# Attention with a feed-forward block: four heads side by side in the weighing, and alternating rounds

## What was changed

A group of four heads is now one unit. Its pairs run key tile by key tile, and within one through the four heads (64 pairs). The four column tiles of a weighing hold the four heads, each with its complete sum over all key tiles. So the copy, turning and division come once in four heads, without the reduction. A group has 32 rounds of two score pairs. The odd rounds from 3 on are followed by the weighing of one pair of key tiles (eight matmuls); the last one falls after round 1 of the next group, and the turning after its round 2. Eleven of the even rounds are followed by a piece: 44 places a chunk for the same 40 pieces. Keys are loaded for four heads and a quarter of the keys at a time, in eight transfers in place of six, with the same bytes in all.

```diff
-HEADS = G * H
-PAIRS = TILES // 2
+Q_HEADS = 4
+Q_GROUPS = H // Q_HEADS
+GROUPS = G * Q_GROUPS
+STEPS = TILES // 2
+PAIRS = STEPS * Q_HEADS
 S_RING, P_RING, K_RING = 3, 8, 4
...
+SIZES = [2] * 32
+ENDS = [sum(SIZES[:r + 1]) for r in range(len(SIZES))]
+STARTS = [0] + ENDS[:-1]
+LAST_ROUND, TURN_ROUND = 1, 2
+UNITS = [2 if r % 2 and r > 2 else 0 for r in range(len(SIZES))]
+WEIGHED = [sum(UNITS[:r + 1]) for r in range(len(SIZES))]
+PLACE_ROUND = (4, 6, 8, 10, 12, 16, 18, 20, 22, 26, 28)
+SLOTS = len(PLACE_ROUND)
+TURN_ATT, PROJECT, TURN_Z2, UP, DOWN = 0, 2, 9, 11, 28
...
-                def weigh(m):
-                    hh, d = divmod(m, 4)
-                    if d == 0:
-                        pe.wait_ge(sums_cleared, 1) if hh == 0 else pe.wait_ge(quarters_added, hh)
-                    pe.wait_ge(exps_done, 4 * m + 4)
-                    for i in range(4):
-                        for b in range(2):
-                            q, tile = (2 * i + b) % 4, 4 * d + i + PAIRS * b
-                            last = pe.matmul(ps_sums[32 * q:32 * q + E1, :], values[:, tile, hh % H, :],
-                                             probs[(4 * m + i) % P_RING][:, b, :],
-                                             start=(d == 0 and i < 2), stop=(d == 3 and i >= 2))
-                        if i % 2:
-                            last.then_inc(units_done, 1)
-
...
+                def weigh(gg, unit):
+                    j, b = divmod(unit, 2)
+                    if unit == 0:
+                        pe.wait_ge(sums_cleared, 1) if gg == 0 else pe.wait_ge(group_done, gg)
+                    if b == 0:
+                        pe.wait_ge(exps_done, gg * PAIRS + Q_HEADS * (j + 1))
+                    for hq in range(Q_HEADS):
+                        n = gg * PAIRS + Q_HEADS * j + hq
+                        last = pe.matmul(ps_sums[32 * hq:32 * hq + E1, :], values[:, j + STEPS * b, (gg % Q_GROUPS) * Q_HEADS + hq, :],
+                                         probs[n % P_RING][:, b, :], start=(unit == 0), stop=(unit == 2 * STEPS - 1))
+                    if b == 1:
+                        last.then_inc(steps_done, 1)
...
-                for hh in range(HEADS):
-                    c, h = divmod(hh, H)
-                    for d in range(4):
-                        scores(hh, 4 * d)
-                        scores(hh, 4 * d + 1)
-                        if d == 1 and hh > 0:
-                            turn_sums(hh - 1)
-                        scores(hh, 4 * d + 2)
-                        if c > 0 and d != 1:
-                            out_piece(c - 1, slot_of(h, d))
-                        scores(hh, 4 * d + 3)
-                        if hh > 0 or d > 0:
-                            weigh(4 * hh + d - 1)
...
+                for gg in range(GROUPS):
+                    c, group = divmod(gg, Q_GROUPS)
+                    for r in range(len(SIZES)):
+                        for p in range(STARTS[r], ENDS[r]):
+                            scores(gg, p)
+                        if r == LAST_ROUND and gg > 0:
+                            for unit in range(WEIGHED[-1], 2 * STEPS):
+                                weigh(gg - 1, unit)
+                        if r == TURN_ROUND and gg > 0:
+                            turn_sums(gg - 1)
+                        for unit in range(WEIGHED[r] - UNITS[r], WEIGHED[r]):
+                            weigh(gg, unit)
+                        if r in PLACE_ROUND and c > 0:
+                            out_piece(c - 1, group * SLOTS + PLACE_ROUND.index(r))
...
                     dve.wait_ge(sums_turned, gg + 1)
...
+                    dve.reciprocal(inverse, turned[:, :, :, E]).then_inc(inverse_ready, 1)
+                    dve.wait_ge(inverse_ready, gg + 1)
...
+                    dve.tensor_tensor(att[:, :, cols].rearrange("p t (h e) -> p t h e", h=Q_HEADS), turned[:, :, :, 0:E],
+                                      inverse.unsqueeze(3).broadcast_to([P, GT, Q_HEADS, E]), ALU.mult).then_inc(group_done, 1)
```

More of the change, by code:

```diff
@@ L27 @@
 REACH = 120.0
-HEADS = G * H
-PAIRS = TILES // 2
+Q_HEADS = 4
[3 more added lines that the diff above has]
+PAIRS = STEPS * Q_HEADS
 S_RING, P_RING, K_RING = 3, 8, 4
-Q_GROUPS, Q_HEADS = 4, H // 4
-FILL_K, FILL_Q = 16 * 6, 16 * 8
+K_STEPS = STEPS // 4
+K_PAIRS = K_STEPS * Q_HEADS
+FILL_K, FILL_Q = 16 * 8, 16 * 10
 RSQRT_STEPS = 12
+SIZES = [2] * 32
[7 more added lines that the diff above has]
+TURN_ATT, PROJECT, TURN_Z2, UP, DOWN = 0, 2, 9, 11, 28
 class Scope:
@@ L95, in adaln_layer @@
         values = sb("values", [P, TILES, H, E1])
-        keys = sb("keys", [P, K_RING, HALF], F16)
+        keys = sb("keys", [P, K_RING, Q_HEADS, K_STEPS * P], F16)
         asks = sb("asks", [P, H, BANK], F16)
@@ L192, in _ @@
                 for b in range(2):
-                    pool.memset(keys[64 * b + 32:64 * b + 64, :, :], -float(1 << KAPPA_BITS)).then_inc(kappa_set, 1)
+                    pool.memset(keys[64 * b + 32:64 * b + 64, :, :, :], -float(1 << KAPPA_BITS)).then_inc(kappa_set, 1)
                     pool.wait_ge(kappa_set, b + 1)
@@ L385, in adaln_layer, with load_keys @@
             "shift_set", "shift_turned", "split_step", "shift_stored"))
-        def load_keys(eng, hh):
-            h, slot = hh % H, hh % K_RING
+        def load_keys(eng, part):
+            group, quarter = divmod(part, 4)
+            head, slot = (group % Q_GROUPS) * Q_HEADS, part % K_RING
             for b in range(2):
[L391 to L395, removed]
+                first = b * HALF + quarter * K_STEPS * P
+                by_head = parts_dram[:, head * E:(head + Q_HEADS) * E, first:first + K_STEPS * P].rearrange("s (h e) n -> s e h n", e=E)
+                rows = keys[64 * b:64 * b + 64, slot, :, :]
+                eng.dma_start(rows[0:E], by_head[0]).then_inc(k_in[slot], 16)
+                eng.dma_start(rows[E:2 * E], by_head[0]).then_inc(k_in[slot], 16)
+                eng.dma_start(rows[2 * E:3 * E], by_head[1]).then_inc(k_in[slot], 16)
+                eng.dma_start(rows[3 * E:3 * E + KEEP], by_head[1, 0:KEEP]).then_inc(k_in[slot], 16)
         def load_asks(eng, c, group):
@@ L550, in adaln_layer @@
         sums_sb = a.take("sums_sb", BANK)
-        inverse = a.take("inverse", GT)
-        whole = a.take("whole", GT * E1).rearrange("p (t e) -> p t e", t=GT)
+        inverse = a.take("inverse", GT * Q_HEADS).rearrange("p (t h) -> p t h", t=GT)
         st2 = a.take("st2", GT * 6).rearrange("p (t s) -> p t s", t=GT)
@@ L556, in adaln_layer @@
         rsqrt_work2 = a.take("rsqrt_work2", 3 * GT).rearrange("p (s t) -> p s t", s=3)
[L558 to L561, removed]
+        (sums_cleared, scores_ready, exps_done, steps_done, sums_copied, sums_turned, inverse_ready,
+         group_done) = (sem(n) for n in (
+             "sums_cleared", "scores_ready", "exps_done", "steps_done", "sums_copied", "sums_turned",
+             "inverse_ready", "group_done"))
         (xn_in, xb_ready, att_turned, af_ready, proj_mm, x1_ready, n_stats, n_mom, n_rstd, z1_ready, scaled, hid_ready,
@@ L574, in wide @@
             return v.unsqueeze(1).broadcast_to([P, GT, D])
-        def slot_of(h, d):
-            return None if d == 1 else 3 * h + (0, None, 1, 2)[d]
         def load_x(eng, o):
@@ L591, in _ @@
                 load_shifts(sp, 0, 0)
+                load_keys(sp, 2)
+                load_keys(sp, 3)
                 for group in range(1, Q_GROUPS):
-                    load_keys(sp, group + 1) if group + 1 < K_RING else None
                     load_asks(sp, 0, group)
@@ L606, in _ @@
                 load_x(sp, 0)
-                for hh in range(HEADS):
-                    c, h = divmod(hh, H)
[L609 to L615, removed]
+                for part in range(4 * GROUPS):
+                    sp.wait_ge(scores_ready, K_PAIRS * (part + 1))
+                    if part + K_RING < 4 * GROUPS:
+                        load_keys(sp, part + K_RING)
+                    c, within = divmod(part, 4 * Q_GROUPS)
+                    if within % 4 == 3 and c + 1 < G:
+                        load_asks(sp, c + 1, within // 4)
+                        load_shifts(sp, c + 1, within // 4)
+                    if within == 0 and c > 1:
                         sp.wait_ge(y_ready, 2 * (c - 2) + 2)
                         store_y(sp, c - 2, 1)
-                    if h == 8 and c > 0:
+                    if within == 8 and c > 0:
                         sp.wait_ge(x1_ready, 2 * c)
                         load_x(sp, c)
-                    if h == 13 and c > 0:
+                    if within == 14 and c > 0:
                         sp.wait_ge(y_ready, 2 * (c - 1) + 1)
@@ L653, in tanh @@
                     act.activation(half_tanh[:, f % 2, :], half_in[:, f % 2, :], ACT.Tanh).then_inc(tanh_done, 1)
[L655 to L659, removed]
+                tanh_after = {}
+                for f in range(FT):
```

(200 more changed lines are left out.)

## What the kernel has to compute

```python
h = layernorm(x) * (1 + ca) + sa
q = einsum('bnhd,hed->bnhe', heads(h), Wq)
scores = einsum('bnhe,bmhe->bhnm', q, q) / NORM
y = einsum('bhnm,bmhe->bnhe', softmax(scores), q).reshape(B, N, D) @ Wp.T + bp
x = x + ga * y
h = layernorm(x) * (1 + cb) + sb
hf = layernorm(h) * ln_gamma + ln_beta
z = silu(hf @ w1 + fc1_bias) @ w2 + fc2_bias          # 256 -> 1024 -> 256
out = x + gb * (h + 0.5 * z)
```

## The kernel as it stood

| | |
|---|---|
| median of three runs | 2234.79 us |
| the profiled execution | 2229.72 us, its span 2227.4 us, mean granted TensorE clock 0.979 |
| TensorE busy | 2010.8 us, 90% |
| ScalarE busy | 1990.1 us, 89% |
| VectorE busy | 541.6 us, 24% |
| chain that ended last | PE 66%, ACT 15%, DVE 8%, issue 5% |
| exponentials (L664) | 2048, 1918.6 us busy, 101.5 us idle before them, 90.5 of it released by scores L688 |
| weighing (L700) | 8192 instructions, 988.3 us busy |
| tanh (L653) | 56, mean 631 ns |
| DMA | 66572 packets, 107.45 MB, 16.2% of 16 engines' span |

### Profiler output for the unedited kernel

The page is one execution under the profiler, slowest core; times in us unless marked ns, Lnnn a source line. Parts: engine busy times, 40 slices in busy tenths (PEclk is TensorE's granted clock), DMA queues, the critical chain, the costliest instruction groups (busy, mean ns, idle before and its releaser), DMA issues.

```text
span 2227.4 us, 34350 instructions
## 1 busy us (share of the span) xinstructions
PE 2010.8 (90%) x14087; PEld 598.4 (27%) x14087; DVE 541.6 (24%) x1289; ACT 1990.1 (89%) x2161; POOL 91.6 (4%) x42
## 2 busy tenths in 40 slices
PE   5578889899999999899998999999998999989995
PEld 3312222222322223222322223222332223222233
DVE  7513101421124211421014211322014211232113
ACT  2489999999998999999998999989998999989980
POOL 2000000100001000100001000000001000010001
PEclk9889999999999999999999999999999999999997
DMA  3251111111111111112111111111111111111000
GB/s 124 80 169 47 47 44 41 45 40 43 46 50 40 47 47 45 49 28 56 43 52 38 45 50 39 46 40 54 39 55 38 40 44 51 44 33 42 28 10 10
DMA packets 66572, 107.45 MB, mean 48 GB/s; under 512 B 15344, under 2 KB 49776, under 8 KB 66160
## 3 DMA queue, kind: packets, MB, share of 16 engines
q1 hardware_dynamic: 66416, 105.26, 16.2%
HBM read 96.56 MB, written 8.65 MB: 47 GB/s over the span
## 4 chain that ended last, share of the span: by engine, by line
PE 66%; ACT 15%; DVE 8%; issue 5%; DMA 0%; ACTq 0%; SPq 0%; DVEq 0%
PE attend_sums L700 34%; PE attend_scores L688 16%; ACT attend_probs L664 14%; PE attend_out L733 5%; PE attend_out L728 5%; DVE attend_sums_sb L818 3%; PE attend_sums L709 3%; PE attend_out L719 1%; ACT attend_half_tanh L653 1%; DVE attend_rsqrt_work L73 1%; DVE attend_rs L68 1%; PE attend_scores L728 1%; PE attend_scores L733 1%; DVE attend_st L847 1%; DVE z L873 0%
## 5 line engine op out<-in xcount | busy, mean ns | idle before, releaser
L664 ACT ACTIVATE attend_probs<-attend_scores 128x1024 f32<-128x1024 f32 x2048 | 1918.6, 1033 | 101.5 <-PE attend_scores L688 90.5
L700 PE MATMUL attend_sums<-attend_probs,values 128*17 128x512 f32 x8192 | 988.3, 600 | 0.2 <-ACT attend_probs L664 0.2
L688 PE MATMUL attend_scores<-asks,keys 64*128 64x512 f16 x4096 | 648.8, 384 | 85.3 <-ACT attend_probs L664 71.0
L688 PEld LDWEIGHTS attend_scores<-asks,keys 64*128 64x128 f16 x4096 | 151.6, 93 | 838.0 <-ACT attend_probs L664 681.8
L700 PEld LDWEIGHTS attend_sums<-attend_probs,values 128*17 128x17 f32 x8192 | 189.5, 97 | 467.2 <-issue 413.5
L818 DVE COPY attend_sums_sb<-attend_sums 128x512 f32<-128x512 f32 x128 | 88.5, 691 | 869.1 <-PE attend_sums L700 869.1
L733 PE MATMUL attend_out<-w,hidden 128*128 128x256 f32 x448 | 126.6, 405 | 0.0
L728 PE MATMUL attend_out<-attend_ffn_in,w 128*128 128x512 f32 x224 | 126.0, 645 | 0.0
L883 DVE TENSOR_SCALAR attend_half_in<-attend_out,b_col 128x512 f32<-128x512 f32 x56 | 42.0, 751 | 336.5 <-PE attend_out L728 336.5
L709 PE MATMUL attend_sums<-ident,attend_sums_sb 128*128 128x128 f32 x512 | 83.9, 286 | 35.3 <-DVE attend_sums_sb L818 35.3
L733 PEld LDWEIGHTS attend_out<-w,hidden 128*128 128x128 f32 x448 | 75.9, 189 | 45.1 <-issue 39.3
(11 more groups left out here) (130 smaller groups left out, 604.2 us busy)
## 6 DMA issues: line engine op xcount, KB each, us to landing
keys<-parts_dram SPq DMA_DIRECT2D x256, 128.0 KB
keys<-parts_dram SPq DMA_DIRECT2D x256, 64.0 KB
keys<-parts_dram SPq DMA_DIRECT2D x256, 56.0 KB
asks<-parts_dram SPq DMA_DIRECT2D x192, 64.0 KB
start_x_in<-L_attn_x SPq DMA_DIRECT2D x8, 512.0 KB, 6.3
parts_dram<-start_q_parts SPq DMA_DIRECT2D x16, 256.0 KB, 2.5
attend_x_now<-L_attn_x SPq DMA_DIRECT2D x8, 512.0 KB, 7.5
out<-attend_base SPq DMA_DIRECT2D x16, 256.0 KB, 5.8
```

What stands on the lines that cost most here:

```text
L664: act.activation(probs[n % P_RING], ps_scores[:, 2 * slot:2 * slot + 2, :], ACT.Exp, scale=scale)\
L688: last = pe.matmul(ps_scores[:, 2 * (n % S_RING) + b, :], keys[rows, hh % K_RING, j * P:(j + 1) * P], asks[rows, h, :], start=True, stop=True)
L700: last = pe.matmul(ps_sums[32 * q:32 * q + E1, :], values[:, tile, hh % H, :], probs[(4 * m + i) % P_RING][:, b, :], start=(d == 0 and i < ...
```

## Forecast, written ahead of the run

TensorE was taken to set the pace with pieces, ScalarE without. Gains of 2.6 and 4 us a chunk, less about 1 us and a few tenths of stall, net 5 us, over 7 chunks 35 us: 2199 us, range 2172 to 2228.

## Measured

The kernel now needs 2.7% less time.

The changed kernel takes 2172.68 us (median of four runs, 2170.7 to 2174.11), the kernel before in the same comparison 2233.44 us. The ratio is 0.9727, 95% interval 0.971 to 0.9744: 61 us less.

The account below looks back on a forecast made before the run.

Parts of the forecast that it names:

- TensorE sets the pace with pieces, ScalarE without: Rows 1 stretch: a quarter with a piece takes TensorE 3.98 us; without one, ScalarE's four exponentials take about 3.70.
- Fewer turnings of sums, 2.6 us a chunk: In each chunk, three of every four turnings go; twelve quarters fall from 3.92 to about 3.70 us, 2.6 us.
- The first chunk, which was forecast to stay: The first chunk, bound by ScalarE, was to keep its time, as were start and tail.
- A few tenths: At the group's border the first weighing waits for the division, costing a few tenths of a us.
- The forecast of 5 us net: Gain left in each of 7 chunks with pieces after the new stalls: 5 us, 35 us in all.
- Tanhs and the lead: Tanhs once in two piece rounds balance ScalarE and TensorE; empty rounds let TensorE get ahead: 4 us a chunk.
- About 1 us of new stall from the norms: VectorE's norms must fit between the pieces of rounds 16 and 26, some 19 us: about 1 us stall a chunk.
- The other side: Norm chain and division wait stall TensorE 5 us and 4 x 1 us a chunk: about 2252 us; slower: 0.10.

## Looking back

### Why the prediction was right in direction and too small

The prediction was 2199 us with a range from 2172 to 2228; 2172.68 us was measured, at the very end of the range. The gain was 61 us where 36 had been forecast.

**The main cause, in two parts.** The first part, 25.7 us net, is the end of a stall in the old order. In each of seven chunks TensorE waited 2.87 us for z2, the result of VectorE's second norm. Behind six of these waits its granted clock fell; in one of the longest cases it was 0.52 over 5 us, and a weighing took 3.61 us in place of 1.91. Four exponentials took 8.26 us there on average, in place of 3.67. With the second norm begun sooner and nothing else changed, the kernel before took 2198.21 us in place of 2231.56: 33.4 us. The changed order keeps a shorter wait of 1.53 us with the clock at 1.00, which costs 7.7 us (2165.02 us when the pieces that need z2 come one place later). The second part, and the larger, is the regrouping itself, 33.2 us between the two orders when neither stalls (28.6 in seven chunks and 2.0 in the first by the traces). The equal rounds of two score pairs are 9.5 us of it (2182.2 us with rounds of three and one); what the four heads side by side and the new places of the pieces share of the rest was not run apart.

**TensorE sets the pace with pieces, ScalarE without: right.** A pair of rounds with a piece takes 3.97 us in the changed kernel, 3.98 was forecast from the old quarter. Without a piece four exponentials take 3.67.

**Fewer turnings of sums, 2.6 us a chunk: about right.** A quarter with a turning took 3.92 us and an empty pair of rounds takes 3.67, so twelve of them give 3.0 us. Heads 12 to 15, which have no tanh in either order, went from 63.37 to 62.66 us: before, twelve distances of 3.98 and four of 3.92; after, eleven of 3.98, four of 3.67 and one of 4.19. About 0.3 us of this is a piece that moved to another group. The first chunk, which was forecast to stay, gained 2.0 us (241.0 to 239.0).

**"A few tenths" for the wait on the one division of four heads: too small.** The distance with the turning is 4.19 us in place of 3.92, as the first weighing waits 0.27 us for the division (8.4 us in 31 waits). That is 1.1 us a chunk over four borders. The forecast of 5 us net leaves about 0.6 for it.

**Tanhs and the lead, 4 us a chunk by estimate: too large.** In the first linear layer two pairs of rounds with one tanh take 4.15 + 3.80 = 7.95 us, 8.03 was forecast. Heads 8 to 11 gained 1.54 us, twice what heads 12 to 15 did. But the whole of the regrouping is 252.8 - 248.7 = 4.1 us a chunk; with the 1.1 us of the borders added and the 3.0 us of the turnings taken off, some 2.2 us are left for the tanhs and the lead. This is what remains, and not a run of its own.

**About 1 us of new stall from the norms: right in size.** The wait is 1.53 us, and taking it away gave 7.7 us over seven chunks.

**The step that failed** is that the chain of VectorE's two norms, for which TensorE has to wait, was charged to the new order alone. The trace of the kernel before, from which the length of the second norm was read, has that norm end at 1195.90, and behind it VectorE's next copy of sums at 1201.23. The copy before was at 1180.98: 20.25 us from one head to the next, where the head before took 14.94. The stall was in the old order too, and larger. A chunk took 257.3 us, and 252.8 with the second norm begun sooner, so the old stall was worth 4.5 us a chunk, and the new one 249.7 - 248.7 = 1.0. The terms that the prediction had come, as measured, to 3.0 + 2.2 - 1.1 - 1.0 = 3.1 us a chunk where it forecast 5; the term that it left out adds 4.5, which gives 7.6, where 7.5 was measured. So the two errors offset each other in part, and it is luck that the time lies within the range, by less than 1 us.

**The other side**, 2252 us, was forecast for a stall of 5 us in each chunk and 1 us at each of four borders. With the piece one pair of rounds earlier the stall is that long (5.18 us), and the kernel takes 2217.31 us. Even so it isn't slower than before, as the kernel before had its own. But it shows how near the edge was: one place in a list of eleven moves the time by 44.6 us.

**The clock.** In this case all seven waits of 1.53 us left it at 1.00. Behind the seven waits of 2.87 us it fell in six and stayed in one. Where it stayed, the four exponentials took 6.60 us; where it fell, 8.17 to 9.20 (9.19 in the case with 0.52 over 5 us), which adds up to 10.8 us over the six chunks, beside some 20 us for the waits themselves. With the piece placed a pair of rounds sooner it was 0.62 over 6 us behind a wait of 5.18, and 2.35 us came on top of 3.65 us more of waiting. The Trainium skill, page "TensorE: Matmul & The Clock Gate", part 1, "The HAM clock gate", describes a gate that sets the array's clock by how busy it was recently, with 1.2 GHz as the idle state. The traces agree, with full speed ahead of the wait and again a few microseconds later, except behind the one wait of 2.87 us that left it at 1.00.

### What to carry to other kernels

Before a change of order is costed, look for the stalls that the old order has: list the distances between starts of the instruction that repeats most, and explain each that stands out, with its granted clock; the averages over the whole kernel hide a stall of 5 us in 257. A piece of side work in an in-order queue should be placed by when its input is ready, with a reserve: here, starting the first steps of the producer's chain one head earlier was worth 33 us in the old kernel, and taking the result one place later 7.7 us in the new one. An interleaving is then best tried over its placement constants: one of them moved by one step made 44.6 us here, more than the 33.2 us of the whole regrouping.

### What the runs showed of the hardware

VectorE's small steps can be held up by GpSimd. In the changed kernel the root of the second norm runs while GpSimd adds 1024 columns; its steps of four columns:

```profile
1149.32 2.40 POOL L660 TENSOR_TENSOR attend_base<-attend_base,b_gb 128x1024 f32<-128x1024 f32 x1
1149.50 2.24 DVE L88 TENSOR_SCALAR attend_rs<-attend_rsqrt_work 128x4 int32<-128x4 int32 x1
...
1151.97 2.22 DVE L93 SCALAR_TENSOR_TENSOR attend_rsqrt_work<-attend_rsqrt_work 128x4 f32<-128x4 f32 x1
```

The same two steps of the first norm took 0.17 and 0.16 us. Each of these two delays of 2.1 us is longer than the 1.53 us that TensorE then waits. The kernel before had them too, with 2.21 and 2.23 us, together more than its wait of 2.87. A run with the GpSimd adds moved and nothing else was not made, so what they cost by themselves is not shown. In the old order with the statistics done sooner, the GpSimd adds fell ahead of the root and both steps took 0.17 us and less; from the aggregate to z2 it was 4.2 us (1175.97 to 1180.13). The Trainium skill, page "SBUF — State Buffer", section "Who interferes with whom", says that a VectorE instruction in a mode of two ports, or one with two SBUF inputs beside a GpSimd instruction that reads SBUF, contends with GpSimd for a shared pair of ports, and that the second to come is blocked for the whole of the first. The trace agrees in time: each of the two ends just as a GpSimd add does (1149.32 + 2.40 and 1149.50 + 2.24). The step of 2.22 us has two inputs; the one of 2.24 us has a single one, and no trace here shows its mode.

Nearly twice as many DMA packets for the same bytes (121859 against 66572) cost nothing that shows: the DMA queue's share rose from 16.2% to 17.9%, and among TensorE's waits in the trace there is none for keys.
